# The last two batches' expert picks spread over the partitions by TensorE instead of by a DRAM round trip

### What does this kernel compute?

```python
logits = flat @ router_weight.T + router_bias          # [2048, 8]
_, topk_idx = jax.lax.top_k(softmax(logits), 2)
y = jnp.einsum('th,ehk->tek', flat, weight) + bias[None]
sel = jnp.take_along_axis(y, topk_idx[:, :, None], axis=1)
out = sel.sum(axis=1)                                  # the two experts' rows, unweighted
x = x + out
```

### Which lines change?

For batches 0 and 1 nothing changes. For batches 2 and 3 SyncE no longer stores and reloads the picks. TensorE makes each of their 16 broadcast rows by a bf16 matmul instead: the weights are column `e` of an 8x8 identity repeated 128 times (8 partitions by 128 columns), the moving operand is the batch's 8 rows of picks (8 partitions by 512), and the result, row `e` on all 128 partitions, goes to PSUM bank 6 or 7 in turn. VectorE's multiply reads its second operand from that bank. The spread of pair n+2 stands in TensorE's order right before the expert matmul of pair n, from pair 14 on.

```diff
-            for b in range(NB):
+            for b in HALVES[0]:
                 sp.wait_ge(sem("rows3_ready"), b + 1)
                 sp.dma_start(pick_rows3[b], chosen_rows[0:E3, b, :]).then_inc(sem("rows3_stored"), 16)
                 sp.wait_ge(sem("rows3_stored"), 16 * (b + 1))
-                if b >= 2:
-
-                    sp.wait_ge(sem("picked_ready"), (b - 1) * E3)
...
+            PICK_BANKS = (6, 7)
+            FIRST_SPREAD = HALVES[1][0] * E3
+
+            def spread_pick(n):
+
+                b, e = divmod(n, E3)
+                if n < FIRST_SPREAD or n >= NB * E3:
+                    return
+                pe.wait_ge(sem("rows3_ready"), max(b, HALVES[1][1]) + 1)
+                if n >= FIRST_SPREAD + 2:
+
+                    pe.wait_ge(sem("picked_ready"), n - 1)
+                mm(bank(PICK_BANKS[n % 2]), eye_b[0:E3, e:e + 1].broadcast_to([E3, P]), chosen_rows[0:E3, b, :]).then_inc(sem("b_spread"), 1)
...
                 mm(bank(4 * (b % 2)), bias3[0:E3, :], sel3[0:E3, b, :], True, False)
                 for e in range(E3):
+                    spread_pick(b * E3 + e + 2)
                     pe.wait_ge(sem("picked_ready"), b * E3 + e + 1)
                     mm(bank(4 * (b % 2)), w_e3[:, e, :], picked[:, e % RP, :], False, e == E3 - 1).then_inc(sem("y3_added"), 1)
...
                     n = b * E3 + e
-                    if e % (E3 // 2) == 0:
+                    if b in HALVES[1]:
+                        dve.wait_ge(sem("b_spread"), NSCAN + n - 2 * E3 + 1)
+                        pick = bank(6 + n % 2)
+                    else:
+                        pick = picks3[:, b % 2, e, :]
+                    if e % (E3 // 2) == 0 and b in HALVES[0]:
                         loaded, before_ = picks3_loaded[n // (E3 // 2)]
                         dve.wait_ge(loaded, before_ + 16)
...
-                    v.tensor_tensor(picked[:, e % RP, :], h[:, b, :], picks3[:, b % 2, e, :], ALU.mult).then_inc(sem("picked_ready"), 1)
+                    v.tensor_tensor(picked[:, e % RP, :], h[:, b, :], pick, ALU.mult).then_inc(sem("picked_ready"), 1)
```

### Where does the old version spend its time?

The page is one execution under the profiler, slowest core; times in us unless marked ns, Lnnn a source line. Parts: engine busy times, 40 slices in busy tenths (PEclk is TensorE's granted clock), DMA queues, the critical chain, the costliest instruction groups (busy, mean ns, idle before and its releaser), DMA issues.

```text
span 1106.4 us, 12022 instructions
## 1 busy us (share of the span) xinstructions
PE 930.8 (84%) x3687; PEld 427.3 (39%) x3714; DVE 599.5 (54%) x1206; ACT 495.2 (45%) x932; POOL 305.9 (28%) x307
## 2 busy tenths in 40 slices
PE   5799999999799899998667985976877776887898
PEld 2344545454222222332233762422332343544433
DVE  2223223433888878777214445369999542544455
ACT  4233223232267667776722331675655421445710
POOL 9100000000001110110373553056656555434110
PEclk9799999999899999999968996979989886989879
DMA  8660000030011211210142105100000201311023
GB/s 174 182 237 0 1 1 1 1 93 0 23 52 49 78 49 45 64 43 3 49 111 70 52 28 161 37 11 1 0 1 10 67 30 50 100 34 48 5 85 106
DMA packets 81329, 59.52 MB, mean 54 GB/s; under 512 B 23422, under 2 KB 75704, under 8 KB 81172
## 3 DMA queue, kind: packets, MB, share of 16 engines
q1 hardware_dynamic: 74932, 51.00, 16.4%
q0 software_dynamic: 6336, 7.77, 2.3%
HBM read 38.41 MB, written 21.87 MB: 54 GB/s over the span
## 4 chain that ended last, share of the span: by engine, by line
PE 55%; issue 19%; DVE 13%; ACT 6%; SPq 3%; DMA 2%; POOL 1%; another core or an unknown queue 1%; DVEq 0%; POOLq 0%; ACTq 0%
PE psum L857 53%; ACT sb_scr L1886 3%; DVE sb_scr L2606 3%; DVE sb_scr L2981 2%; DVE sb_scr L2990 2%; ACT psum L1886 1%; ACT sb_qstack L1886 1%; SPq L629 1%; PE psum L1013 1%; DMA sb_scr<-tiles_out 1%; SPq L690 1%; POOL sb_scr L800 1%; SPq L634 1%; DVE sb_scr L2468 0%
## 5 line engine op out<-in xcount | busy, mean ns | idle before, releaser
L1886 ACT ACTIVATE sb_scr<-psum 128x512 f32<-128x512 f32 (+5 forms) x592 | 298.3, 538 | 368.5 <-PE psum L857 225.7
L2606 DVE TENSOR_REDUCE sb_scr<-psum 128x2 f32<-128x1024 f32 x128 | 154.6, 1222 | 40.3 <-PE psum L857 40.0
L761 POOL DMA_DIRECT2D sb_heads<-sb_scr x48 | 24.8, 524 | 439.9 <-DVE sb_scr L2622 439.6
L857 PE MATMUL psum<-sb_wide,sb_scr 128*128 (+1 forms) x532 | 121.2, 357 | 7.2 <-DVE sb_scr L3142 5.7
L800 POOL TENSOR_TENSOR sb_scr<-sb_scr 128x512 f32<-128x512 f32 x64 | 82.5, 1294 | 95.5 <-ACT sb_scr L1886 50.2
L857 PE MATMUL psum<-sb_kstack,sb_qstack 96*128 96x512 bf16 x256 | 98.3, 395 | 11.4 <-DVE sb_scr L2606 8.5
L2532 DVE TENSOR_SCALAR sb_scr<-psum,sb_b 128x512 f32<-128x512 f32 x48 | 34.6, 748 | 116.6 <-PE psum L857 116.6
L1886 ACT ACTIVATE sb_scr<-psum,sb_b 128x512 f32<-128x512 f32 x48 | 31.2, 684 | 143.1 <-PE psum L857 143.1
L857 PE MATMUL psum<-sb_qstack,sb_kstack 128*128 128x512 bf16 x233 | 90.0, 392 | 4.8 <-ACT sb_scr L1886 3.3
L857 PE MATMUL psum<-sb_h,sb_wide 128*128 128x512 f32 x192 | 88.5, 597 | 0.8 <-ACT sb_scr L1886 0.8
L857 PEld LDWEIGHTS psum<-sb_wide,sb_scr 128*128 128x128 f32 x532 | 76.0, 201 | 30.9 <-issue 29.2
(11 more groups left out here) (338 smaller groups left out, 1371.2 us busy)
## 6 DMA issues: line engine op xcount, KB each, us to landing
sb_qstack<-q_bounce SPq DMA_DIRECT2D x48, 96.0 KB
sb_kstack<-k_bounce SPq DMA_DIRECT2D x144, 32.0 KB
sb_scr<-pick_rows SPq DMA_DIRECT2D x8, 512.0 KB
sb_scr<-tiles_in SPq DMA_DIRECT2D x22, 129.0 KB
expert_in<-sb_scr SPq DMA_DIRECT2D x4, 645.0 KB, 6.4
tiles_in<-sb_scr SPq DMA_DIRECT2D x4, 645.0 KB, 8.3
sb_scr<-expert_in SPq DMA_DIRECT2D x8, 322.5 KB, 3.0
expert_out<-sb_scr SPq DMA_DIRECT2D x4, 512.0 KB, 5.0
```

The source lines that it names most:

```text
L761: pool.dma_start(heads[at:at + DH, b % 2, :], head_out(n)[32 * j:32 * j + DH, :]).then_inc(sem(f"heads_packed{b % 2}"), 16)
L857: return nc.tensor.matmul(out_, w, r, start=start, stop=stop, **kw)
L1886: return nc.scalar.activation(out_, in_, func, **kw)
L2606: v.reduce_max(headmax[:, g % 2, t:t + 2, j], banks, AX.X).then_inc(sem("maxed"), 1)
```

### What were the times without the change?

| | before |
|---|---|
| median of 3 executions | 1104.46 us (1103.23 to 1106.42) |
| profiled execution, its own time | 1108.25 us |
| its span in the trace | 1106.4 us |
| TensorE matmuls busy | 930.8 us (84%) |
| VectorE busy | 599.5 us (54%) |
| ScalarE busy | 495.2 us (45%) |
| share of the chain of waits that is TensorE | 55% |
| mean DMA rate | 54 GB/s |

### Faster or slower?

Slower: a run takes 0.62% more time than it did.

The kernel with the change takes 1112.83 us (median of 13 executions, 1108.64 to 1117.01), beside 1106.42 us for the kernel before (13 executions, 1103.23 to 1109.01). The ratio is 1.0062, 95% interval [1.0043, 1.0081]: slower by about 6.9 us (4.8 to 9.0); the two medians themselves differ by 6.41 us.

What follows compares the result with a forecast made beforehand. The prediction took TensorE to bound the kernel where the change acts. Spread columns of 3.4 us and row changes of 5.1 us summed to 8.5 us more, for a forecast of 1113.0 us, range 1108.5 to 1115.0 us.

Steps and rivals of the forecast that it cites:

- That TensorE bounds the stretch, and VectorE keeps up: Batches 2 and 3: TensorE busy 8.60 of 8.60 us; VectorE, 0.69 us against about 1.45 us per pair, adds no wait.
- That taking the DRAM trip away shortens nothing: Batches 2 and 3: the round trip is ahead of its use, so removing it shortens nothing on the path.
- That 8-row matmuls between 128-row ones leave gaps: TensorE, batches 2 and 3: each change between 8 and 128 rows costs 0.19 us, read around the bias matmul.
- The rival forecast: TensorE's gap at the bias matmul has another cause, such as semaphore waits; spreads run at 0.215 us each, giving 1107.9 us.
- The size of the gaps: TensorE, 14 of 16 spreads: 0.38 us each, 5.3 us, perhaps 4.8 with a shorter bf16 load; 5.1 in the sum.
- The time itself: Whole kernel: 1113.0 us, range 1108.5 to 1115.0; chance of slower by over 0.3% 0.89.

### Why was the prediction right, and where a term was too large?

The main cause of the slower kernel, shown: the 16 added spreads run on the engine that bounds this stretch. They lengthen it by 7.64 us (20.21 to 27.85 us at a granted clock of 1.00), of which 3.4 us are their columns (16 x 0.215) and 4.2 us are gaps, 0.30 us for each of the 14 spreads of 8 rows that stand between matmuls of 128 rows. The whole kernel became 1.0062 times as long (1.0043 to 1.0081), about 6.9 us (4.8 to 9.0).

**That TensorE bounds the stretch, and VectorE keeps up** was right. TensorE was busy for all of an 8.6 us window of it before; with the change VectorE's multiply takes 0.69 us of the 1.37 us that a pair takes, and it waits for TensorE for the rest. With the 16 spreads added to the old kernel and read by nobody, so that no handover depended on them, the stretch took 27.83 us, the same.

**That taking the DRAM trip away shortens nothing** was right. That same kernel still made the trip, even with one wait of VectorE of 1.30 us for its DMA, and its stretch was no longer than the change's 27.85 us. The 2.1 MB less of DMA gave nothing back: the multiply that had waited was done over 3 us before TensorE used its result.

**That 8-row matmuls between 128-row ones leave gaps**, read before the run from three distances around the one bias matmul per batch, was right, and was what made the forecast more than the 3.4 us of plain columns. With the same spreads made on 128 rows, their waits, type, banks and reader unchanged, the stretch took 23.48 us instead of 27.85. With the spreads of 8 rows made two at a time, it took 25.45 us, since the gaps come per change of rows. This is shown for 8 rows beside 128 and not for every change: in an earlier stage of the kernel before, two bf16 matmuls of 96 rows took 0.43 us from start to the start of the 128-row transposes behind them, their columns alone, at a granted clock of 1.00. The rival forecast, in which the bias matmul's gaps had another cause and the spreads cost 3.4 us, falls with these two. The Trainium skill, page "TensorEngine Tiling (Array Packing)", section Key Properties, says "Mode switching requires drain", where a mode is how many rows and columns a tile of the array has. If a matmul of 8 rows stands in another mode than one of 128, which no run here shows by itself, the traces agree: behind the 128-row matmuls ahead of a bias matmul the next start came 0.09 us late, behind a spread of 8 rows 0.10 us, and between matmuls that all had 128 rows there was no such delay.

**The size of the gaps** is the step that missed. The prediction took 0.38 us per spread (5.3 us, or 4.8 if the bf16 load were shorter, and 5.1 in the sum), the bias matmul's price. A delay of 0.09 us at each of two changes and a load of 0.10 us after each made that up. Measured are 0.30 us, 4.2 us in all: 0.10 us behind the spread, and 0.20 us behind the expert matmul, which by the reading of the bias matmul are the f32 load of its weights (0.10) and the delay at the next change (0.09). The load of the spread's own bf16 weights shows no cost: from a spread to the next start it is 0.31 us both where its load was late (1078.16 to 1078.47) and where it came early, under the bias matmul (1080.49 to 1080.80). The price was borrowed from an f32 matmul of the same rows, whose load is longer: 0.29 us for two f32 loads of 8 rows, 0.09 us for one bf16. The Trainium skill, page "TensorE: Matmul & The Clock Gate", section Weight-path perf modes, names a fast weight load for 128 columns of a type other than f32. By that rule, the trace agrees: 0.09 to 0.10 us for a bf16 load, 0.19 us for an f32 one under a running pass. The stretch thus grew by 7.64 us where 8.5 us were forecast.

**The time itself**: 1113.0 us were forecast (range 1108.5 to 1115.0) and 1112.83 us measured, but that closeness is partly luck. The forecast stood on the three executions known before, with a median of 1104.46 us; over 13 executions the kernel before had 1106.42 us. As a difference, 8.5 us were forecast and 6.9 (4.8 to 9.0) measured, which the trace's 7.64 us fits.

### What carries over to other kernels?

Before moving work onto an engine, ask which engine the stretch is bound by. Here a DRAM trip that finished ahead of its use cost nothing, and the TensorE instructions put in its place, on a path that TensorE bounds, cost all of their time. The price of a TensorE instruction also depended on its neighbours. A broadcast of 0.215 us cost 0.515 us, because it had 8 rows of weights between matmuls of 128; the same broadcast with zeros up to 128 rows cost no gap, and two of 8 rows in a row paid the gap once. To compare kernels whose totals scatter by several us (here 1098.79 to 1110.04 us for one kernel on one chip), measure start to start over the stretch at the same granted clock in the traces.

### What did the runs show that was not expected?

- The late weight load of an 8-row bf16 spread adds nothing that can be seen, as told above: 0.31 us to the next start with an early load and with a late one.
- With spreads of 128 rows the stretch was 0.17 us under its expected 23.65 us, and the place is behind the two bias matmuls. In the kernel before, an expert matmul follows there, and its eight passes took 3.54 us to the next transposes: 3.44 and the 0.10 us of a late f32 load. With a 128-row bf16 spread in front, the four spreads and eight passes took 1088.75 - 1084.44 = 4.31 us, which is 0.86 + 3.44 with 0.01 us left over. So 0.09 us of the late load are saved, twice.
- Of five profiles, the stretch from the router to the first transposes took 35.4 to 35.6 us in four and 39.13 us in one, the kernel before's. The kernel with the spreads alone does the same work there, DRAM trip included, in 35.42 us. The granted clock of the long one was lower in two places: 0.55 from 1052.0 to 1060.5 us and 0.50 from 1074.5 to 1080.0 us, where the same work of the kernel after had 0.87 and 0.83. Why, in that one execution, was not settled.
- The DRAM trip of the first batch, which the change leaves as it is, does lie on the chain of waits. The critical view of the kernel after:

```profile
1047.58 1.31 DMA pick_rows<-sb_scr
...
1048.90 4.11 DMA sb_scr<-pick_rows
...
1053.04 0.70 DVE sb_scr L3282
...
1053.79 8.01 PE psum L854 x18
```

VectorE was idle for 0.45 us until that DMA, and TensorE for 0.90 us until VectorE's first multiply. Spreads by TensorE would have an idle engine to use there, and, by an estimate from these idle times, 0.45 us at most to win; no run tried it.
